# A two-layer transformer kernel on one core: scratch rows of three parts side by side, the order on SP in the second attention layer, and expert stores begun by ScalarE

## The diff under test

Three things change.

1. The scratch `pair` holds for each of its 128 rows (64 of q, 64 of k) three parts side by side instead of two planes. `sp_out` writes them with four DMAs: q's hi and lo together, k's lo, k's hi, and hi of both as the third part. That is 768 KB instead of 512 KB. `sp_stacks` then reads all 48 partitions of a stack and sequence with one DMA, 4 of 192 KB instead of 12 of 64 KB. In a stack the three parts of a channel are now neighbours; both stacks have the same order, so the products are the same. The wait values follow (64 for 192 and 16).
2. On SP the maxima stand ahead of the stacks, and the stacks one slot later.
3. The store of an expert tile is begun by ACT, behind its copy, instead of by SP.

```diff
-        pair_scr = [nc.dram_tensor(f"pair{p}", [2, P, 2 * T], F32, kind="Internal").ap() for p in range(2)]
+        pair_scr = [nc.dram_tensor(f"pair{p}", [P, 3, 2 * T], F32, kind="Internal").ap() for p in range(2)]
...
                 if n >= 2:
-                    sp.wait_ge(S.stacks[n % 2], n // 2 * 192)
-                sp.dma_start(pair_scr[n % 2].rearrange("r p t -> p r t"), R.split[:, :, :].bitcast(F32))\
-                    .then_inc(S.qk_out, 16)
+                    sp.wait_ge(S.stacks[n % 2], n // 2 * 64)
+                parts = R.split[:, :, :].bitcast(F32)
+                hi, lo, dst = parts[:, 0:1, :], parts[:, 1:2, :], pair_scr[n % 2]
+                sp.dma_start(dst[0:64, 0:2, :], parts[0:64, :, :]).then_inc(S.qk_out, 16)
+                sp.dma_start(dst[64:P, 0:1, :], lo[64:P]).then_inc(S.qk_out, 16)
+                sp.dma_start(dst[64:P, 1:2, :], hi[64:P]).then_inc(S.qk_out, 16)
+                sp.dma_start(dst[:, 2:3, :], hi).then_inc(S.qk_out, 16)
...
-                for stack, row, lay in ((R.Q, 0, (0, 1, 0)), (R.K, 64, (0, 0, 1))):
+                for stack, row in ((R.Q, 0), (R.K, 64)):
                     for v in range(2):
-                        for i, r in enumerate(lay):
-                            src = pair_scr[n % 2][r, row:row + 64, v * T:(v + 1) * T]
-                            b0 = 64 * v + HD * i
-                            sp.dma_start(stack[b0:b0 + HD, n % Q3, :, :].bitcast(F32),
-                                         src.rearrange("(h d) t -> d h t", h=4)).then_inc(S.stacks[n % 2], 16)
+                        src = pair_scr[n % 2][row:row + 64, :, v * T:(v + 1) * T]
+                        sp.dma_start(stack[64 * v:64 * v + 48, n % Q3, :, :].bitcast(F32),
+                                     src.rearrange("(h d) i t -> (d i) h t", h=4)).then_inc(S.stacks[n % 2], 16)
...
-                for n in at(s, 3):
-                    sp_stacks(sp, n)
                 for n in at(s, 9):
                     sp_maxima(sp, n)
+                for n in at(s, 4):
+                    sp_stacks(sp, n)
...
-            def sp_store(sp, i):
-                sp.wait_ge(S.y, i + 1)
-                sp.dma_start(sorted_tile(ys, i), R.y[:, i % 4, :]).then_inc(S.y_out[i % 4], 16)
+            def act_store(act, i):
+                act.wait_ge(S.y, i + 1)
+                act.dma_start(sorted_tile(ys, i), R.y[:, i % 4, :]).then_inc(S.y_out[i % 4], 16)
...
                         act_y(act, i - 2)
+                        act_store(act, i - 2)
...
-                    if tile_live(i - 2):
-                        sp_store(sp, i - 2)
```

More of the change, by code:

```diff
@@ L957, in act_qkT @@
                 if n > 0:
-                    act.wait_ge(S.qk_out, n * 16)
+                    act.wait_ge(S.qk_out, n * 64)
                 nc.scalar.copy(R.split[:, 0, :], ps[4][:, :]).then_inc(S.qkT_hi, 1)
@@ L968, in sp_out @@
                 if n >= 2:
-                    sp.wait_ge(S.stacks[n % 2], n // 2 * 192)
-                sp.dma_start(pair_scr[n % 2].rearrange("r p t -> p r t"), R.split[:, :, :].bitcast(F32))\
-                    .then_inc(S.qk_out, 16)
+                    sp.wait_ge(S.stacks[n % 2], n // 2 * 64)
[5 more added lines that the diff above has]
+                sp.dma_start(dst[:, 2:3, :], hi).then_inc(S.qk_out, 16)
             def sp_stacks(sp, n):
-                sp.wait_ge(S.qk_out, n * 16 + 16)
+                sp.wait_ge(S.qk_out, n * 64 + 64)
                 if n >= Q3:
                     sp.wait_ge(S.main_ps, (n - Q3) * UN + UN)
-                for stack, row, lay in ((R.Q, 0, (0, 1, 0)), (R.K, 64, (0, 0, 1))):
+                for stack, row in ((R.Q, 0), (R.K, 64)):
                     for v in range(2):
-                        for i, r in enumerate(lay):
-                            src = pair_scr[n % 2][r, row:row + 64, v * T:(v + 1) * T]
-                            b0 = 64 * v + HD * i
-                            sp.dma_start(stack[b0:b0 + HD, n % Q3, :, :].bitcast(F32),
-                                         src.rearrange("(h d) t -> d h t", h=4)).then_inc(S.stacks[n % 2], 16)
+                        src = pair_scr[n % 2][row:row + 64, :, v * T:(v + 1) * T]
+                        sp.dma_start(stack[64 * v:64 * v + 48, n % Q3, :, :].bitcast(F32),
+                                     src.rearrange("(h d) i t -> (d i) h t", h=4)).then_inc(S.stacks[n % 2], 16)
             def pe_rows(pe, n, k):
                 if k == 0:
-                    pe.wait_ge(S.stacks[n % 2], n // 2 * 192 + 192)
+                    pe.wait_ge(S.stacks[n % 2], n // 2 * 64 + 64)
                 m = 2 if k < 2 else 4
```

## The computation

```python
x = x + _L0_attn_ref(_layernorm(x), wq, wk, wv, wo)          # 16 heads of 16, rope, causal
x = x + _L0_ffn_ref(_layernorm(x), w_gate_up, w_down)        # silu(gate) * up, 1024 wide
x = x + _L1_attn_ref(_layernorm(x), Wq, bq, Wk, bk, Wv, bv, Wo, bo)   # 16 q heads, 4 kv heads
x = x + _L1_ffn_ref(_layernorm(x), Wg, W1, W2, W3)           # 8 experts, top 2 of each token
```

```python
qg = q.reshape(B, N_KV, g, T, d)
scores = jnp.einsum('bhgnd,bhsd->bhns', qg, k) * (1.0 / jnp.sqrt(jnp.float32(d)))
att = jax.nn.softmax(jnp.where(mask, scores, -jnp.inf), axis=-1)
```

## Baseline

| | us |
|---|---|
| three runs | 1306.76, 1307.41, 1314.73 (median 1307.41) |
| the profiled execution | 1306.36 |
| its span | 1304.6 |
| PE busy | 1000.2 (77%) |
| DVE busy | 681.1 (52%) |
| ACT busy | 496.1 (38%) |
| POOL busy | 411.2 (32%) |

### Its profile

How to read it: one execution, slowest core, us unless ns; L and a number is a source line. 1 busy time by engine, 2 the same in 40 slices (tenths; PEclk the granted TensorE clock), 3 DMA queues, 4 the chain that set the end, 5 groups by cost and what they waited for, 6 DMA issues and landing times.

```text
span 1304.6 us, 23187 instructions
## 1 busy us (share of the span) xinstructions
PE 1000.2 (77%) x7533; PEld 834.4 (64%) x7572; DVE 681.1 (52%) x1655; ACT 496.1 (38%) x1062; POOL 411.2 (32%) x540
## 2 busy tenths in 40 slices
PE   3788999998885999999997667776860368978830
PEld 3567777777663888888886556555750357867730
DVE  4667777777642354444433545446852134445533
ACT  2244555555452333333333334343310034534420
POOL 4244444444322200000001544313364710033235
PEclk8789999999996999999998778787555679989975
DMA  6443434344410700000000333201022323345534
GB/s 205 135 135 117 142 120 143 122 141 125 138 52 20 312 1 1 1 0 0 1 1 8 119 112 99 87 27 30 1 72 89 113 89 107 106 134 171 159 110 131
DMA packets 105983, 119.83 MB, mean 92 GB/s; under 512 B 16198, under 2 KB 97612, under 8 KB 105804
## 3 DMA queue, kind: packets, MB, share of 16 engines
q1 hardware_dynamic: 99756, 101.98, 25.0%
q0 software_dynamic: 6144, 16.79, 4.0%
HBM read 64.04 MB, written 54.00 MB: 90 GB/s over the span
## 4 chain that ended last, share of the span: by engine, by line
PE 49%; SPq 11%; DVE 10%; DMA 9%; issue 8%; another core or an unknown queue 5%; ACT 4%; POOL 3%; POOLq 0%; DVEq 0%; ACTq 0%
SPq L757 5%; PE bank L1454 4%; PE bank L1455 4%; PE bank L1456 4%; DMA m_xt<-sorted_in 4%; SPq L983 3%; PE bank L344 2%; PE bank L1510 2%; PE bank L1512 2%; PE bank L1513 2%; PE bank L1884 2%; PE bank L291 2%; DVE a_negm L601 2%; DMA a_Q<-a_msplit 2%
## 5 line engine op out<-in xcount | busy, mean ns | idle before, releaser
L490 ACT ACTIVATE a_prob<-bank 128x512 f32<-128x512 f32 x192 | 104.3, 595 | 96.8 <-PE bank L323 96.7
L601 DVE TENSOR_REDUCE a_negm<-bank 128x2 f32<-128x512 f32 (+1 forms) x192 | 123.0, 682 | 30.9 <-PE bank L291 30.3
L1964 POOL DMA_INDIRECT m_yg<-sorted_out,m_rows x64 | 60.6, 947 | 187.5 <-DMA sorted_out<-m_y 133.7
L1454 PE MATMUL bank<-f_xF_hi,wff_hi 128*128 128x512 f32 x256 | 103.3, 403 | 1.4 <-DVE f_xF_lo L1417 1.4
L1455 PE MATMUL bank<-f_xF_lo,wff_hi 128*128 128x512 f32 x256 | 101.9, 398 | 0.0
L1456 PE MATMUL bank<-f_xF_hi,wff_lo 128*128 128x512 f32 x256 | 101.8, 398 | 0.0
L1477 DVE TENSOR_TENSOR f_hf<-bank,f_sg 128x512 f32<-128x512 f32 x64 | 44.2, 691 | 100.0 <-PE bank L1456 81.7
L1902 DVE TENSOR_TENSOR m_h<-bank,m_sg 128x176 f32<-128x176 f32 (+1 forms) x156 | 35.6, 270 | 116.2 <-ACT m_sg L1893 97.8
L704 POOL TENSOR_SCALAR_AFFINE_SELECT a_prob<-a_prob 128x1024 f32<-128x1024 f32 x64 | 68.4, 1093 | 50.5 <-ACT a_prob L490 50.0
L1469 ACT CAST f_h_hi<-f_hf 128x512 fp32r<-128x512 f32 x64 | 39.7, 620 | 96.3 <-DVE f_hf L1477 96.3
L1510 PE MATMUL bank<-wff_hi,f_h_hi 128*128 128x256 f32 x256 | 71.6, 280 | 0.4 <-DVE x_res L1549 0.4
(11 more groups left out here) (246 smaller groups left out, 3006.5 us busy)
## 6 DMA issues: line engine op xcount, KB each, us to landing
scr<-a_split SPq DMA_DIRECT2D x64, 256.0 KB, 2.7
a_Q<-scr SPq DMA_DIRECT2D x192, 64.0 KB, 2.3
a_K<-scr SPq DMA_DIRECT2D x192, 64.0 KB, 2.3
m_xt<-sorted_in SPq DMA_DIRECT2D x78, 128.0 KB
sorted_out<-m_y SPq DMA_DIRECT2D x78, 128.0 KB
sorted_in<-f_zeros SPq DMA_DIRECT2D x12, 768.0 KB, 8.5
pair<-b_split SPq DMA_DIRECT2D x8, 512.0 KB, 3.0
out<-x_res SPq DMA_DIRECT2D x32, 128.0 KB
```

Of the source, the lines that this page charges most:

```text
L490: nc.scalar.activation(o, src, ACT.Exp, scale=float(HD) ** -0.5).then_inc(S.exps, 1)
L601: nc.vector.tensor_reduce(R.negm[:, p, j, heads[0]:heads[0] + n], ps[bank][:, :].rearrange("p (h k) -> p h k", h=n), axis=AX.X, op=ALU.max ...
L1454: pe.matmul(o[:, :], wh, xh, start=(c == 0), stop=False)
```

## Timing with the edit

New time over old: 0.9705, so faster.

The changed kernel takes 1269.6 us (median of 4 runs, 1268.6 to 1270.6) against 1307.1 us (median of 4, 1304.0 to 1314.7). The ratio is 0.9705, 95% interval 0.9662 to 0.9747: 38 us less. The forecast was 1267.

The account below looks back on a forecast made before the run. PE's waits for maxima queued behind stacks were taken to bound the second attention, PE itself the experts, with loads held behind stores. 1306.4 - 21.8 - 6 - 12 = 1266.6, beside the median 1267 us; range 1247 to 1288.

Parts of the forecast that it names:

- Maxima ahead of stacks: Second attention, five intervals between scratch writes: PE's wait for the maxima goes, periods of 14.5 us, 21.8 us less (14 to 25).
- The other chain that was named as next late: Second attention: layernorm on DVE, POOL, ACT's normalising and rope, then PE's transposes to the next maxima split, 15.1 us a period.
- The clock: Second attention: without stalls of five microseconds PE's clock stays up, taking 0.6 us off each period, 15.1 to 14.5.
- The sign that was named, over 0.9: Sign that the forecast is right: PE's clock in the second attention's phase is over 0.9.
- the two pieces of 15.1 us: One attention period: 9.8 us from maxima split to end of rope, 5.2 us from PE's transposes to the next split.
- The tail: Second attention behind 843.78 us: one long wait of up to 7.3 us left, 6 us of it counted as gain (2 to 9).
- Stacks: Second attention: four DMAs, a slot later, land at about 815, needed at 818 to 819; worth nothing now.
- The cover of 3 us: Second attention: time between the stacks' expected landing and the score rows' need; at the bad end up to 1 us a pair lost.
- Experts: Expert tiles: with stores on ACT, loads wait for their buffer alone and PE's tile waits go, 12 us less (4 to 18).
- stores give nothing: Rival for the experts, chance 0.12: tiles come late for the DMA engines' sake, loads still wait; 1278 us.
- the slower rival: Experts, chance 0.04: a DMA issue on ACT is dear, 1.4 us; the kernel is over 1% slower (1320 us).
- ACT's code loading: Rival, chance 0.10: 78 more ACT instructions bring one or two more waits for code, 19 us, 1285; or -5 us.

Follow-up runs that it names:

- the four buffers: The changed kernel with four stack buffers instead of three, the split maxima moved into a free part of a weight tile: 1260.2 us, ratio 0.9636.

## Afterwards

### Why the prediction was right, step by step

**Maxima ahead of stacks: right, size and all.** The five intervals took 72.4 us where 72.5 was written. The wait went (35.1 to 0.4 us). The order alone gives it, and undoing the order loses 14 us of the stage. The other chain that was named as next late is now first among PE's waits, L888 for `b_rot` with 6.5 us.

**The clock: up in the intervals, but not as far as named.** Windows of the five intervals, before and after:

```profile
749.53:843.78 94.25, 64.08 (x522) 52.45 (x526) 49.71 (x124) 37.16 (x77) 42.49 (x63) 0.81 0.32 98
751.75:824.11 72.36, 60.02 (x516) 47.47 (x520) 49.46 (x123) 36.82 (x77) 41.60 (x62) 0.87 0.62 145
```

The clock rose from 0.81 to 0.87, and PE's busy time fell by 4.1 us for nearly the same work, 0.8 us a period, where 0.6 was taken off the sum for it. The sign that was named, over 0.9, did not come: the averages of single intervals go from 0.76 to 0.96. Without the 0.6 the two pieces of 15.1 us would have given 75.5. The real periods were 14.3, 14.5, 15.2, 15.4 and 13.0 us; that their mean of 14.5 was hit to a tenth is some luck.

**The tail: the mis-sized term, -6 against +1.** The sum priced only the wait and took PE's work in the tail as it was. The wait came out near. Before, PE stood 7.25 us for the maxima; now it stands 3.25 for the stacks:

```profile
857.89 0.80 PE L1057 MATMUL bank<-b_Q,b_K 50*128 50x256 f32 x4 [7.25 <-DMA b_Q<-b_msplit]
837.76 0.61 PE L998 MATMUL bank<-maskb,identb 128*128 128x256 bf16 x2 [3.25 <-DMA b_K<-pair]
```

From the score rows of L1001 (L1004) ahead of the wait to the next mask product behind it, PE took 9.5 us before (849.98 to 859.47) and 4.8 after (833.00 to 837.76), 4.7 less. But the work around it took longer, since the clock fell. Windows of the whole tail before and after, and one like group of products (with v) before and after:

```profile
843.78:895.05 51.27, 35.47 (x372) 25.24 (x372) 25.22 (x50) 18.25 (x35) 10.78 (x14) 0.93 0.08 28
824.11:876.38 52.27, 40.48 (x378) 27.79 (x380) 25.34 (x50) 18.23 (x35) 12.36 (x16) 0.85 0.14 32
...
861.70 1.51 PE L1095 MATMUL bank<-b_prob,b_v 128*32 128x256 f32 x32
839.97 2.79 PE L1098 MATMUL bank<-b_prob,b_v 128*32 128x256 f32 x32
```

PE was busy 40.5 us instead of 35.5 with nearly the same instructions. Three of five such groups took 2.79 us, where all of before took 1.51 to 1.73. Summed over like stretches the slower work costs 4.8 us, and the last 0.9 us come from the mark, which falls that much earlier in PE's list: -4.7 + 4.8 + 0.9 = +1.0. The five other kernels with the same attention code show the same: their tails took 52.6 and 52.7 us at a clock of 0.85, 49.1 at 0.90, 47.5 and 48.9 at 0.93. That is -3.8 to +1.4 against before, all short of -6, and -3.8 and -2.4 even at the clock of before.

**Stacks: the direction right, the size under.** They were issued as the buffer came free and the maxima were out, but landed late. 831.80 to 837.76 is 6.0 us from first issue to PE's start, where the working had 4.1 and 9.8 as ends and took 5.2. The median landing of these DMAs is 4.1 us (2.8 to 5.2), where the working used 2.8 from another transfer. The cover of 3 us was not enough in the tail, by 3.25 us, and once more by 0.70. The scratch writes were issued at 0.51 to 0.62 each, not 0.4: the maxima went out at +3.0 us instead of +2.2, which their cover took.

**Experts: right mechanism, somewhat under.** -17.1 against -12, within 4 to 18. The waits for `m_xt` are gone and the steps behind them too. The working summed the 9.1 us in its two windows; over all tiles (1000 to 1250 us) the kernel before has more than twice that:

```profile
PE bank L1852 <- DMA m_xt<-sorted_in: 21.2, 14, 6.6
```

So neither the 9.1 nor the 18.2 us of idle time, read from 176 of 250 us, was the bound that the working made of it. The rival "stores give nothing" is excluded by the stores alone and by the stores on SP two steps later. The price of an ACT issue was 0.33 us, near the lower bound of 0.32 to 1.39, and its silu still waits 0.8 to 0.9 us for PE: the slower rival needed 1.4.

**The sum: partly luck.** The tail gave 7 us less than forecast and the experts 5 us more. These two misses nearly cancel, so the total of 1269.6 us is nearer to 1267 than its terms are to theirs.

**ACT's code loading: neither better nor worse.** The long stop is still there, 12.9 us (13.62 before); "remote" is again nothing that the program shows (waits of ACT):

```profile
ACT m_sg L1896 <- remote: 12.9, 1, 12.9
```

**What the working missed.** It counted the store on ACT as hidden in the gap before silu, at nothing. Hidden it is: with no store on ACT the step is as long (2.23 and 2.24 us). But a store of an older tile on ACT takes 12 to 15 us off the experts, in five kernels, and nothing in the working or in the runs explains that.

### What to carry to other kernels

Where an engine's queue holds waits, look for the transfer that is ready but stands behind one that isn't, and move the waiting one back. Once the order was right, how many DMAs carried the stacks made no difference that these runs can tell. Before a layout is changed to save issues, try the order alone: it may remove the same wait, and the two gains don't add. And where a compute engine begins the stores, try a result that is some steps old instead of the one that it has just begun to write: here that gave 12 to 15 us on ACT and nothing on SP, for a reason that is open.

### What the runs showed of the hardware

- The granted clock fell without a long stall ahead: in the change PE had waited 1.0 us at most since 810 us and had 0.96 from 811 to 824 us, then 0.59 from 824.1 to 831.0, while it was busy all of that time. From 838 to 845, behind the 3.25 us, it was 0.62, busy again throughout. In the experts it was 1.00 from 1050 to 1080 us, with PE as busy. No run here tells which work keeps it up.
- The same tail of the attention took 47.5 to 52.7 us in six kernels with the same attention code, at clocks from 0.93 to 0.85, the slower ones at the lower clocks.
- A DMA issue of 128 KB on ACT takes 0.33 us (0.326 to 0.344 over 78), nearly as on SP (0.32).
- A scratch write of 128 or 256 KB cost SP 0.51 to 0.62 us to issue, where one of 512 KB had cost 0.39; the four together 2.3 us.
- The same code took 721.3 to 728.7 us up to the second attention. Differences of 4 us in one stage of one execution say nothing; the 9 us of the four buffers, with intervals that overlap (0.9602 to 0.967 and 0.9662 to 0.9747), did not come again.
